# Expert weights broadcast through DRAM, one stationary-probability head per layer, and expert 0's first layer in three-part products

### What does this kernel compute?

```python
x = x + ga * attention_causal(layernorm(x) * (1 + ca) + sa)        # T = 256, C = 128, 16 heads
f = layernorm(x) * (1 + cb) + sb
x2 = f + softmax(q k^T / sqrt(8)) v @ w_o + b_o                    # q, k, v from layernorm(f)
h = layernorm(x2) * ln2_g + ln2_b
topv, topi = top_k(h @ gate_w + gate_b, 2)
ew = sum(one_hot(topi, 8) * softmax(topv)[..., None], axis=1)      # [T, 8]
hid = relu(einsum('td,edf->etf', h, W1) + b1[:, None, :])          # [8, T, 512]
moe = einsum('etd,te->td', einsum('etf,efd->etd', hid, W2) + b2[:, None, :], ew)
out = x + gb * (x2 + moe)
```

### What was edited?

Three things are changed, and the order tables and the warm-up counts with them.

- `last_values` keeps only head 15. Heads 12 to 14 go to `weighted_values` as group 3 (`A3`), with a copy (`y3`), transposes (`T3`) and a normalisation (`n3`); head 15 is normalised by `z0`.
- GpSimd splits the first layer of expert 0 into two fp32r parts in place of building `expert_rows`. `first_up` runs the gate product first, then twelve fp32r products.
- The expert weights `ew` are written to DRAM and read back by a broadcasting DMA of 1 MB into `ew_bc`, all experts at once; `spread_weights` and its ScalarE copies are gone. The transposed weights for the second biases are made by a plain transpose. There are four down banks, where there were three. In the last expert, the engines that round the two halves of the hidden values are exchanged, and a sum is moved between them.

The core of the diff:

```diff
-WARM = {"start": 39, "shift": 4, "silu": 2, "hT0": 16, "v": 8, "end0": 1, "wo0": 1, "x1": 15, "stats1": 17,
-        "f": 3, "stats2": 13, "h1": 9, "end1": 2, "wo1": 3, "xf2": 19, "stats3": 1, "h3": 5}
+WARM = {"start": 38, "shift": 3, "silu": 1, "hT0": 6, "v": 2, "end0": 14, "wo0": 11, "x1": 21, "stats1": 20,
+        "f": 5, "stats2": 16, "h1": 1, "end1": 3, "wo1": 5, "xf2": 26, "stats3": 1, "h3": 14}
 
 PE_ORDER = (
-    "P0 V0 R1,R0 P1 W5 R2,R3 P2 W1 R5,R4 W3 S0 R7,R6,C0 C1 P3 C2,C3,R8,R9 S1 M0 R10,C5,R11,C4 A0 C6,R12,R13,C7 "
-    "T0 S2 R15,C8,R14,C9 A1 C11 C10 W2 S3 T1 W6 C12,C13 A2 C14,C15 W4 L12 T2 L13 L14 L15",
-    "W4 P0 W2 V0 W4 R1,R0 P1 W9 R2,R3 P2 R4 R5 W5 S0 R7,R6,C0,C1 W13 R9 C2 C3,R8 S1 P3 R11,C5 R10,C4 A0 C7,C6 "
-    "R13 R12 S2 T0 W4 R15,C8,R14,C9 A1 C10 C11 S3 T1 W3 C12 C13 A2 C14,C15 W3 T2 L13 L14 L12 L15",
+    "P0 W5 V0 R1,R0 P1 W4 R2,R3 P2 W2 R4,R5 S0 W11 R7,C0,R6,C1 P3 C3,R9,R8,C2 S1 M0 R10,R11,C5,C4 A0 "
+    "R12,C7,R13,C6 W6 S2 T0 R14,R15,C8,C9 A1 C10,C11 T1 S3 C13,C12 A2 C14,C15 T2 W5 A3 L0 L1 T3",
+    "P0 V0 W5 W7 R0,R1 P1 W7 R2,R3 P2 R4 R5 S0 W7 R6 C1,C0,R7 W7 W4 C3 R8,C2,R9 S1 P3 C5,R10,R11 C4 A0 C6,C7,R13 "
+    "R12 S2 T0 W3 W1 R15,R14,C8,C9 A1 C10 C11 S3 W5 T1 C13,C12 A2 C14 C15 W3 T2 A3 W3 L0 T3 W3 L1",
 )
 ACT_ORDER = (
-    "q0 k0 q1 k1 v0 q2 k2 s0 e0 e1 q3 k3 e3 e2 s1 m0 e5 e4 y0 e6 e7 s2 e9 e8 y1 e11 e10 s3 e12 e13 e14 e15",
-    "q0 k0 q1 k1 v0 k2 q2 s0 e0 e1 e2 e3 s1 q3 k3 e5 e4 y0 e7 e6 s2 e8 e9 y1 e10 e11 s3 e12 e13 e14 e15",
+    "q0 k0 q1 k1 q2 k2 s0 v0 e0 e1 q3 k3 e3 s1 e2 m0 e4 e5 y0 e7 e6 s2 e8 e9 y1 e10 e11 s3 e12 e13 y2 e14 e15",
+    "q0 k0 q1 k1 v0 q2 k2 s0 e1 e0 e3 e2 s1 q3 k3 e4 e5 y0 e6 e7 s2 e8 e9 e10 e11 s3 e12 e13 e14 e15",
 )
 DVE_ORDER = (
-    "q0 k0 x1 x0 q1 k1 x3 x2 q2 p0 x4 x5 k2 x6 x7 q3 p1 x9 x8 k3 g0 x11 x10 g1 g2 p2 x13 x12 g3 g4 n0 x15 x14 p3 "
-    "n1 y2 n2 n3",
-    "q0 k0 x0 x1 q1 k1 x2 x3 x4 x5 q2 k2 x7 x6 x8 x9 q3 x11 k3 x10 x13 x12 n0 x14 x15 n1 y2 n2 n3",
+    "q0 k0 x1 x0 q1 k1 x2 x3 p0 q2 x5 x4 k2 x7 x6 p1 q3 x9 x8 k3 x10 x11 g0 g1 p2 g2 x12 x13 g3 x15 n0 x14 p3 n1 "
+    "g4 n2 y3 z0 n3",
+    "q0 k0 x0 x1 q1 k1 x2 x3 q2 x4 x5 k2 x6 x7 x8 x9 q3 x11 k3 x10 x13 x12 x15 x14 n0 y1 n1 y2 n2 y3 n3 z0",
 )
...
-        up_bank, down_bank = bank[0:4], (bank[4], bank[5], bank[7])
+        up_bank, down_bank = bank[0:4], (bank[4], bank[5], bank[7], bank[6])
         DOWN = len(down_bank)
-        out_bank = (turn_bank, bank[0])
+        out_bank = (bank[1], bank[0])
+        gate_bank = turn_bank
 
 
         xT_bank = (k_bank, q_bank)
...
+            sp.wait_ge(ew_done, 2)
+            sp.dma_start(ew_dram.rearrange("(t p) e -> p t e", p=P), ew[:, :, 0:E]).then_inc(ew_out, 16)
+            sp.wait_ge(ew_out, 16)
+            sp.dma_start(ew_bc[:, :, :].rearrange("p t e -> p (t e)"),
+                         ew_dram.rearrange("t e -> (t e)")[None, :].to_broadcast([P, T * E])).then_inc(ew_bc_in, 16)
...
-            pool.tensor_tensor(expert_rows[:, :, :], ident[:, 0:E][:, :, None].to_broadcast([P, E, P]),
-                               ident[:, E:2 * E][:, :, None].to_broadcast([P, E, P]), ALU.add).then_inc(consts, 1)
-
-            pool.wait_ge(ew_done, 2)
+
+            pool.wait_ge(W_landed[0], 16)
+            pool.tensor_tensor(first_parts[0][:, :], W_first[:, 0:DFF], one[:, 0:1].to_broadcast([P, DFF]), ALU.mult).then_inc(first_split, 1)
+            pool.wait_ge(first_split, 1)
+            pool.tensor_tensor(first_parts[1][:, :], W_first[:, 0:DFF], first_parts[0][:, :], ALU.subtract).then_inc(first_split, 1)
+
             pool.wait_ge(xf2_done, NT)
             pool.tensor_tensor(xf2_gb[:, :, :], xf2[:, :, :], over_tiles(mod[:, GB, :]), ALU.mult).then_inc(gb_step, 1)
+            pool.wait_ge(norm_done, 3 * NT)
             pool.wait_ge(gb_step, 1)
             pool.tensor_tensor(base[:, :, :], x1[:, :, :], xf2_gb[:, :, :], ALU.add).then_inc(base_done, 1)
...
+                    if e == 0 and j == 0:
+                        act.wait_ge(ew_step, 2)
+                        act.activation(t_exp[:, :, :], t_dif[:, :, :], ACT.Exp).then_inc(t_exp_done, 1)
...
             for e in range(E):
                 relus(e)
-                if e == 0:
-                    act.wait_ge(ew_step, 2)
-                    act.activation(t_exp[:, :, :], t_dif[:, :, :], ACT.Exp).then_inc(t_exp_done, 1)
                 if e == 2:
                     act.wait_ge(ewT_full, 1)
                     act.activation(ewT[:, :], turn_bank[:, 0:T], ACT.Copy).then_inc(ewT_done, 1)
-                if 3 <= e < 3 + E // 2:
-
-                    m = e - 3
-                    act.wait_ge(ew_bc_full, m + 1)
-                    act.activation(ew_bc[:, 2 * m:2 * m + 2, :], turn_bank[:, :].rearrange("p (e t) -> p e t", e=2),
-                                   ACT.Copy).then_inc(ew_bc_done, 1)
...
+            def last_normalize(L, t):
+
+                dve.wait_ge(last_full, L * NT + t + 1)
+                inverse = y_inv[L][:, GROUPS - 1, t, GH - 1, :]
+                dve.reciprocal(inverse, row_bank[t][:, HD:HD + 1]).then_inc(y_inv_done, 1)
+                dve.wait_ge(y_inv_done, L * Y_STEPS + Y_AT[L][f"z{t}"])
+                dve.tensor_scalar(y_norm[L][:, t, LAST, :], row_bank[t][:, 0:HD], inverse, None, ALU.mult).then_inc(y_done, 1)
...
             def weigh(e):
                 dve.wait_ge(down_full, e + 1)
-                dve.wait_ge(ew_bc_done, e // 2 + 1)
-                dve.tensor_tensor(weighted[:, e, :], down_bank[e % DOWN][:, 0:T], ew_bc[:, e, :], ALU.mult).then_inc(weighted_done, 1)
+                if e == 0:
+                    dve.wait_ge(ew_bc_in, 16)
+                dve.tensor_tensor(weighted[:, e, :], down_bank[e % DOWN][:, 0:T], ew_bc[:, :, e], ALU.mult).then_inc(weighted_done, 1)
...
                 then(ins)
-                then(dve.tensor_tensor(ew[:, :, :], picked[:, 0, :, :], picked[:, 1, :, :], ALU.add))
                 dve.wait_ge(ew_done, 1)
-                then(dve.tensor_copy(ew_parts[:, :, 0:E], ew[:, :, :]))
-                dve.tensor_tensor(ew_parts[:, :, E:2 * E], ew[:, :, :], ew_parts[:, :, 0:E], ALU.subtract).then_inc(ew_done, 1)
+                dve.tensor_tensor(ew[:, :, 0:E], picked[:, 0, :, :], picked[:, 1, :, :], ALU.add).then_inc(ew_done, 1)
...
             expert_weights()
             for e in range(1, E):
                 lows(e, 0)
+                if e == E - 1:
+                    accumulate(e - 2)
                 lows(e, 1)
                 if e == 3:
                     weigh(0)
@@ -818,8 +828,7 @@
                     weigh(2)
                 if e >= 4:
                     weigh(e - 1)
-                    accumulate(e - 2)
-            accumulate(E - 2)
+                    accumulate(e - 2 if e < E - 1 else e - 1)
             weigh_last()
...
-                last = last_of(ACT_AT[L], "e", heads_of(g))
-                if L == 0:
+                heads = [n for n in heads_of(g) if n != LAST]
+                if L == 0 and g < GROUPS - 1:
                     pe.wait_ge(masked, (GH * g + GH) // 2)
                 else:
...
                 for t in range(NT):
-                    for n in range(GH * g, GH * g + GH):
+                    for n in heads:
...
-            def last_values(L, n, tq):
-
-                in_halves = ACT_AT[L][f"e{n}"] == HEADS
-                if in_halves and tq == 0:
+            def last_values(L, tq):
+
+                if tq == 0:
                     pe.wait_ge(half_done, L + 1)
-                elif in_halves or tq == 0:
-                    pe.wait_ge(cols_free, L * HEADS + ACT_AT[L][f"e{n}"])
-                if tq == 0 and PE_AT[L][f"L{n}"] == 1:
                     pe.wait_ge(rows_free, L * HEADS + HEADS)
-                c = n % GH
+                else:
+                    pe.wait_ge(cols_free, L * HEADS + HEADS)
                 keys = range(tq + 1) if L == 0 else range(NT)
                 for t in keys:
                     at = T if L == 0 and t == 1 else T * t + P * tq
-                    p = probs[:, n % RING, :, :].rearrange("p t q -> p (t q)")[:, at:at + P]
-                    ins = pe.matmul(row_bank[tq][:, 32 * c:32 * c + HD + 1], p, v_pad[L][:, t, n, 0:HD + 1],
+                    p = probs[:, LAST % RING, :, :].rearrange("p t q -> p (t q)")[:, at:at + P]
+                    ins = pe.matmul(row_bank[tq][:, 0:HD + 1], p, v_pad[L][:, t, LAST, 0:HD + 1],
                                     start=(t == 0), stop=(t == keys[-1]))
-                if PE_AT[L][f"L{n}"] == GH:
-                    ins.then_inc(last_full, 1)
+                ins.then_inc(last_full, 1)
...
             def first_up():
-                pe.wait_ge(W_landed[0], 16)
+                pe.wait_ge(late_in, LATE)
                 keep_clock(WARM["h3"])
                 pe.wait_ge(h3_done, NT)
-                for j in range(NJ):
-                    pe.matmul(up_bank[j][:, 0:T], W_first[:, P * j:P * (j + 1)], h3[:, :], start=True, stop=True).then_inc(up_full, 1)
-
```

(125 more changed lines are left out.)

66 lines of the change are left out of this document (24 added, 42 removed).

### What does the profiler show before the change?

How to read it: one execution, slowest core, us unless ns; L and a number is a source line. 1 busy time by engine, 2 the same in 40 slices (tenths; PEclk the granted TensorE clock), 3 DMA queues, 4 the chain that set the end, 5 groups by cost and what they waited for, 6 DMA issues and landing times.

```text
span 100.8 us, 1896 instructions; the slowest of 8 cores (98.9 to 100.8 us)
## 1 busy us (share of the span) xinstructions
PE 93.4 (93%) x680; PEld 68.2 (68%) x680; DVE 63.3 (63%) x179; ACT 54.8 (54%) x127; POOL 45.9 (46%) x57
## 2 busy tenths in 40 slices
PE   5979988988999999899999999999999999999980
PEld 2257655544778635555656559863899899999970
DVE  0553786799414574699788521255289757988761
ACT  4314555866660032355996953013877689888500
POOL 6911951437998007999999998000007000000000
PEclk9999999999999589999999999556999999999999
DMA  1989899960000500024000000000000000000001
GB/s 44 155 180 328 258 334 225 264 236 33 3 6 0 188 20 3 0 28 184 0 0 6 0 0 0 0 6 0 0 0 0 0 0 0 10 0 0 0 0 52
DMA packets 3481, 6.46 MB, mean 64 GB/s; under 512 B 640, under 2 KB 2064, under 8 KB 3472
## 3 DMA queue, kind: packets, MB, share of 16 engines
q1 hardware_dynamic: 3184, 6.24, 21.8%
q10 hardware_dynamic: 288, 0.10, 0.4%
HBM read 6.21 MB, written 0.13 MB: 63 GB/s over the span
## 4 chain that ended last, share of the span: by engine, by line
PE 64%; DVE 15%; ACT 7%; DMA 4%; issue 4%; POOL 2%; SPq 0%; DVEq 0%; ACTq 0%; POOLq 0%
PE bank L835 7%; PE bank L1013 7%; PE bank L1160 7%; PE bank L1118 6%; PE bank L865 5%; DMA wmod<-in_L_wmod 4%; PE bank L929 4%; PE bank L995 4%; PE bank L943 3%; PE bank L868 3%; ACT probs L446 2%; PE bank L927 2%; PE bank L1087 2%; PE bank L1137 2%; POOL probs L352 2%
## 5 line engine op out<-in xcount | busy, mean ns | idle before, releaser
L835 PE MATMUL bank<-warm 128*128 128x512 bf16 (+3 forms) x70 | 21.2, 412 | 1.2 <-DVE warm L547 1.1
L446 ACT ACTIVATE probs<-bank 128x384 f32<-128x384 f32 (+1 forms) x30 | 14.8, 542 | 6.8 <-PE bank L940 4.1
L331 POOL TENSOR_TENSOR W_low<-W,W_high 128x1024 fp32r<-128x1024 f32 x7 | 16.5, 2359 | 0.5
L329 POOL TENSOR_TENSOR W_high<-W,one 128x1024 fp32r<-128x1024 f32 x7 | 13.3, 1894 | 4.2 <-DMA W<-in_experts 4.2
L518 ACT ACTIVATE probs<-bank,cols 128x256 f32<-128x256 f32 x32 | 13.4, 467 | 2.2 <-PE bank L1118 1.8
L835 PEld LDWEIGHTS bank<-warm 128*128 128x128 bf16 x70 | 8.4, 124 | 8.6 <-issue 4.1
L760 DVE TENSOR_TENSOR k_stack<-probs,q_stack 128x512 fp32r<-128x512 f32 x14 | 10.0, 721 | 3.4 <-ACT q_stack L525 3.2
L628 DVE TENSOR_REDUCE peak<-bank 128x2 fp32r<-128x512 f32 x16 | 10.4, 686 | 1.7 <-PE bank L929 1.5
L623 DVE TENSOR_REDUCE block_peak<-bank 128x3 f32<-128x384 f32 x16 | 8.2, 551 | 1.3 <-PE bank L927 1.3
L1160 PE MATMUL bank<-q_stack,W_high 128*128 128x256 f32 x28 | 8.2, 292 | 0.1
L1118 PE MATMUL bank<-h_high,W_high 128*128 128x256 f32 x28 | 8.2, 294 | 0.0
(11 more groups left out here) (165 smaller groups left out, 201.8 us busy)
## 6 DMA issues: line engine op xcount, KB each, us to landing
W<-in_experts SPq DMA_DIRECT2D x7, 512.0 KB, 8.0
w_qk<-in_w_qk SPq DMA_DIRECT2D x1, 512.0 KB, 9.0
W_first<-in_experts SPq DMA_DIRECT2D x1, 512.0 KB, 9.7
w_qk<-in_w_qk SPq DMA_DIRECT2D x1, 384.0 KB, 5.6
wmod<-in_L_wmod SPq DMA_DIRECT2D x1, 256.0 KB, 7.3
rows_bc<-in_rows SPq DMA_DIRECT2D x1, 132.0 KB, 6.3
x_in<-in_x SPq DMA_DIRECT2D x1, 128.0 KB, 2.6
wmod<-in_L_wmod SPq DMA_DIRECT2D x1, 128.0 KB, 4.4
```

Of the source, the lines that this page charges most:

```text
L329: pool.tensor_tensor(W_parts[0][:, e - 1, :], landed, one[:, 0:1].to_broadcast([P, WIDE]), ALU.mult).then_inc(w_high, 1)
L331: pool.tensor_tensor(W_parts[1][:, e - 1, :], landed, W_parts[0][:, e - 1, :], ALU.subtract).then_inc(w_low, 1)
L446: act.activation(p[:, 0:width], ps[:, 0:width], ACT.Exp, scale=SCALE).then_inc(cols_free, 1)
L835: pe.matmul(ps[:, 0:P * m], warm[:, :], warm[:, None, :].to_broadcast([P, m, P]), start=True, stop=True)
```

### How fast was the old version?

| what | us |
|---|---|
| time, median of 3 runs | 102.79 (102.36 to 102.90) |
| the profiled execution's own time | 102.6 |
| its span, slowest core (core 1), and the range of the cores | 100.8 (98.9 to 100.8) |
| TensorE busy in the span | 93.4 (93%) |
| VectorE busy, ScalarE busy, GpSimd busy | 63.3, 54.8, 45.9 |
| dummy matmuls, 70 records | 21.2 |
| `last_values`, 56 records | 7.4 |
| layer 1: copy of `av_bank` by VectorE; two transposes; reciprocal and product of the normalisation | 0.42; 0.38; 0.21 and 0.23 |
| one expert's up products, twelve three-part records in a row | 1.43 |
| expert stage from 72 us on: granted clock on the 8 cores | 0.95 to 1.00 |
| 66 to 72 us: granted clock on the 8 cores | 0.66 to 0.94 |

### What was predicted before the run?

The prediction took TensorE to bound the kernel at the attention layers' ends and in the expert stage. It summed 1.6 + 0.8 + 0.5 + 0.5 + 0.9 + 0.2 - 0.5 = 4.0 us saved, giving 98.8 us, between 97.2 and 101.4.

### Faster or slower?

The edit saved 4.7% of the run time.

The changed kernel took 97.55 us (median of 10 runs, 97.22 to 98.66) and the kernel before 102.48 us (median of 10, 101.89 to 103.10). The ratio is 0.9527, with a 95% interval of 0.9488 to 0.9567: 4.9 us less.

A forecast was written before the change was run, and what follows sets the result against it.

The forecast's parts named there:

- End of layer 1: Layer 1's last four heads: a new chain of about 2.8 us where 4.55 stood, 1.6 us saved.
- End of layer 0: Layer 0's last heads: 18 records hold the chain for 1.93 us, less to win, 0.8 us saved.
- First layer of expert 0 in three-part products: Expert stage, first expert's up products: twelve three-part records in place of eight taking 1.99 us, 0.5 us saved.
- Expert weights ready nearly 2 us sooner: Expert stage: gate product first frees VectorE for expert 1's low parts; gain bounded by TensorE's idle time, 0.5 us.
- no spreading matmuls: Expert weights chain: four spreading steps of 0.23 us leave it, 0.9 us saved.
- The way through DRAM: Expert weights by write and broadcast: about 7 us in all, in time or late, 0.5 us lost.
- The way to a slower kernel that the forecast named: Broadcast at an expert load's pace: weights near 92 us, TensorE stands 6 us, end near 104.3; slower given 0.08.
- the rearranged last expert: End of the expert stage: the rearrangement gives perhaps 0.2 us.
- the opening statement: TensorE bounds the kernel where work is removed: matmuls ending each attention layer, and the expert stage; no size given.
- The warm-up counts and the granted clock: Warm-up counts throughout the kernel, set anew: given nothing in the sum.

The follow-up runs named there:

- The attention part alone: Kernel before with the changed attention layers (order tables, heads, normalisation) and their new warm-up counts, expert stage and `h3` as before: 99.24 us beside 103.16.
- The expert stage alone: Kernel before with the changed expert stage and the new count `h3` ahead of it, attention layers and their counts as before: 100.86 us beside 103.16.

### Why was the prediction right, and what it had wrong?

The forecast was 98.8 us (97.2 to 101.4), 4.0 us less than before; the kernel took 97.55, 4.9 us less. The main cause is in the attention layers: three of the four heads in each layer's last group no longer hold TensorE with products that load 128 by 128 probabilities as weights and move 9 columns. The attention part alone took 99.24 us beside 103.16. The kernel before with nothing but those three heads' products left out took 0.9526 of its time (0.9486 to 0.9566), as little as the whole change, though it puts nothing in their place. The expert stage alone took 100.86 us beside 103.16, and its last sum started 1.35 us earlier in the core median.

- **End of layer 1, 1.6 us forecast for taking three heads to the form with stationary values.** Layer 1 became 1.4 us shorter in the core median, and the mechanism held; but the 1.6 mixed two things. The 4.55 us that the forecast took for the four heads were those of the slowest core, whose clock fell within the run. On a core at full clock the same 32 records took 3.64 us. From the last exponentials to the last result transpose that core took 4.04 us, against 3.39 after: 0.65 us of work. On the slowest core it was 4.95; the other 0.9 us was clock. Over the whole of layer 1 the three cores that kept their clock until 64 us took 26.2 to 26.3 us, against 25.2 after, so 1.0 to 1.1 us was gained without any clock. The forecast's 0.8 us for twelve records, by proportion from sixteen, was too little: they took 1.06 us, as long as the sixteen (1.07).
- **End of layer 0, 0.8 us forecast.** The number came out, by luck: the result transposes came 0.8 us earlier in the core median, but the tail that the forecast meant, from the last head's exponentials to the first result transpose, went only from 2.55 us (29.71 to 32.26, slowest core) to 2.48 us (29.32 to 31.80). The rest came ahead of that, in the stretch whose orders and counts were set anew. Which of these did it was not tried.
- **First layer of expert 0 in three-part products, 0.5 us forecast.** Expert 1's products begin 2.8 to 2.9 us after the transposes ahead of the experts, not 3.0 to 3.2: 0.2 us. The products now wait for the rounded input, and the gate product stands ahead of them. This term was mis-sized.
- **Expert weights ready nearly 2 us sooner, 0.5 us, and no spreading matmuls, 0.9 us forecast.** The weights stood 4.4 us after the first of these transposes, where their chain had taken 6.4. From the first to the last up product of experts 1 to 7 the time fell from 20.1 to 18.8 us, 1.3 us; the two terms were not measured apart.
- **The way through DRAM, about 7 us and 0.5 us of loss forecast.** Write and broadcast took 7.3 us (1.6 and 5.7), and the weights landed 1.6 us ahead of their first use. The way to a slower kernel that the forecast named, a broadcast at the pace of an expert's load (512 KB in 8.0 us), did not come. The loss came from another side, the layout they land in. VectorE reads every eighth element, and the product took 0.64 us, not 0.42; with neighbouring elements read (and wrong weights) the kernel took 96.69 us beside 103.16, and the end of the stage was 0.8 us shorter. So the small gain forecast for the rearranged last expert, 0.2 us, became a loss of 0.2, and the opening statement that TensorE bounds the expert stage no longer holds for its end: there VectorE does, and its share of the chain that ended last rose from 15% to 26%.
- **The warm-up counts and the granted clock, given nothing.** This is the step that failed. Before, the granted clock fell to half behind both layers on nearly all cores (0.949 to 0.983 over the span); after, it is 0.997 to 1.000. With the old counts put back the changed kernel took 99.20 us beside 103.16, a quotient of 0.962 where it had 0.953, and the clock fell at the entry to the experts on four of eight cores, whose expert stage took 28.7 to 28.9 us, not 27.4 to 27.5. The counts do it only together with the new attention layers: over the old ones the dips stayed and the kernel took 102.76 us beside 102.82, its new expert stage notwithstanding.

What the clock gave back can be estimated on the slowest core. Behind the layers its two stretches shrank by 0.6 and 0.4 us. Before, the one core that kept its clock behind layer 0 took 5.8 us there, the others 5.9 to 6.2, so some 0.4 of the 0.6 was clock. With the three heads left out, the cores at full clock took 3.5 to 3.6 us behind layer 1, as the changed kernel does, so the 0.4 there was clock. With the 1.0 us within layer 1 that is about 1.8 us of clock and 3.1 us of work. The work fell short of the 4.0 forecast, and the clock, at nothing in the sum, more than made up for it: that the total came so near is in part luck.

Why a run of narrow products lets the clock fall is read only from what went ahead of each fall. Three dummy matmuls of 512 columns between the heads did not hold it and cost 1.2% (0.7% to 1.7%), and with three heads left out seven of eight cores still had one dip, where seven had had two. Leaving the three heads out, with all else as before, removed eight of the fifteen dips that the eight cores had: the run of heads is the larger cause of the dips; that it is the only one is not shown. The new orders also moved dummy matmuls into the ends of the layers, and these were never tried apart from the heads.

### What carries over to other kernels?

Take the price of a step from a core at full clock, and look at how the same step reads on the other cores: a row of the slowest core may hold the clock's loss as well as the work. Products of 9 columns with a full weight load each showed TensorE busy for 3.64 us on end, and the clock fell within or behind them. Tune dummy matmuls after such a run is gone: the new counts over the old heads gave 102.76 us beside 102.82, over the new ones they held the clock. When a broadcast moves from matmuls to a DMA, look at the order in which its reader walks the data: nothing waited for the transfer here, and the stride cost 0.8 us.

### What did the hardware show that was not expected?

- With the new counts over the old attention layers one core's TensorE was busy for 4.00 of 4.00 us (32 to 36 us) and for 6.00 of 6.00 us (66 to 72 us), at a granted clock of 0.58 and 0.65: busy time alone does not tell that the clock holds.
- The same program on eight cores lost its clock at different places: with three heads left out, at 30 to 38 us on three cores, at 60 to 66 us on four, and nowhere on one.
- A product of VectorE with one operand in PSUM and one in SBUF took 0.64 us with the SBUF operand at a stride of eight fp32 elements, and 0.42 us with neighbouring elements, for 256 elements a partition.
- A broadcast of 1 MB from 8 KB in DRAM landed in 5.7 us, and the write of the 8 KB ahead of it took 1.6 us; the loads of an expert's 512 KB took 7.4 us (median).
- Twelve records of three heads with stationary values took 1.06 us in layer 1 and 0.85 in layer 0, as long as the sixteen of four heads (1.07 and 0.86).
